# Attention steps in a new order, with probabilities normalised on GpSimd and one output bank for two heads

## The chip, the cores and the metric

The kernel runs on one core of one Trainium2 chip. The metric is the device time of one execution in microseconds (us); for the kernel before it is the median of three runs.

## The reference

One layer: a causal attention with 16 heads over 4 sequences of 1,024 tokens, then a mixture of experts, both with residuals. The change touches the attention alone. Cut to what matters:

```
x = x + attn(layernorm(x))                     # x: 4 x 1024 x 512, f32
  q = rope(rmsnorm((x @ wq), q_norm_w))        # 16 heads of 128
  latent = x @ w_kv_down                       # 128 wide, shared by all heads
  v = latent @ wv
  k = rmsnorm(concat(rope(latent @ w_k_rope), latent @ w_k_nope), k_norm_w)
  scores = where(causal, q @ k.T / sqrt(128), min)
  out = softmax(scores) @ v                    # exp, row sums, division
  return out @ wo
x = x + moe(layernorm(x))                      # 32 experts, 4 per token, and a shared one
```

## The kernel before, in words

Four stages follow each other: weights are split into a high and a low part (`prepare_weights`), then come the attention, the token part of the experts' stage, and the experts. Every f32 product is three matmuls of such parts (`mm3`, line 40).

**Rounds and steps.** The attention (`attention`, from line 254) works on one batch and one pair of heads at a time: 4 x 8 = 32 rounds. A round has 16 steps, one for each of 8 query tiles (widest first, `tile_of`) and 2 heads. The row tile of step u has 1024, 1024, 896, 896, ... 128 key columns. The list of each step is written out by hand in `attention_bodies` (line 184), and every engine walks the same list, in order, with its own share of each item. There are seven such bodies: a prologue, the first round, the first round of a later batch (`batch_start`), the regular round (24 of the 32), the last of a batch (`batch_end`, which also prepares the next batch's x), the last round of all, and a tail.

**Items of a step**, in the order in which a regular round has them:

- `values` (at steps 6, 10, 14 and step 2 of the next round): TensorE multiplies the transposed probabilities of two query tiles and two heads by the latent, into a bank of `misc`; ScalarE (`oT_hi`) and VectorE (`oT_lo`) copy it out in a high and a low part.
- `turn_qk`: four transposes of one projected tile into a bank of `turn`; ScalarE copies the high part, VectorE (`qkT_lo`) the low one.
- `probs`: the transposes of the probabilities of step u - 2, in one or two chunks, each into a bank of `turn`, copied out the same way (`pT_hi`, `pT_lo`).
- `out`: for one query tile, the product with wv @ wo of each head into a bank of `misc` of its own (lines 795 to 804). VectorE multiplies each by its `row_inv` and adds it to `acc` (line 720); one group's reciprocals are made behind its `values` (line 663).
- `project` (at steps 1, 3, 5, 7, 9, 10, 11, 12): 15 matmuls for q and k of one token tile, into a bank of `misc`. ScalarE squares and sums them (line 602). VectorE multiplies by the norm weights into `qk` (line 656), which it does one step later, behind that step's row maximum. GpSimd makes the reciprocal roots (lines 497 and 500), scales (504) and turns (511 to 518).
- `softmax`: VectorE takes the row maximum (line 652), ScalarE the exponential with its row sum, into `probs` (line 559).
- `scores`: TensorE's score matmuls and the mask for step u + 1 (line 829 is the last).

**What orders the work.** All waits are on counting semaphores. `misc` and `turn` have two banks each, used in turn, so each filling waits until the one before the last has been copied out (`free_bank`, `free_turn`). GpSimd takes part in `stats` and `project` only. Its loop is

```
for what, n, back in s:
    if what == "stats":
        ...
    if what == "project":
        at = (r + 1) * TB + n
        ...
        pool.wait_ge(summed, at + 1)
        ...
        pool.wait_ge(misc_free, misc0 + (body.misc["project", n] + 1))
```

and VectorE's part of a projection, `for i in [... body.steps[index - 1] ... if what == "project"]`, stands behind `dve.wait_ge(slot_filled, r * STEPS + (u + 1))`, the scores of its own step. ScalarE does a step's exponentials behind its copies of `probs`, except in steps with `values`, where they come first. SyncE loads the x tiles behind `xn_ready` and stores `acc` behind `misc_free`.

## Time and profile before

| | |
|---|---|
| runs | 4060.69 us median of 3 (4051.83 to 4061.05) |
| profiled execution | 4065.12 us, its span 4063.4 us, mean granted clock 0.961 |
| TensorE, matmuls | 84% of the span busy |
| VectorE, ScalarE, GpSimd | 55%, 42%, 46% |

Every time below comes from this one profiled execution; the median of the runs is 4.4 us under it. In the rows PE is TensorE's matmuls, PEld its weight loads, DVE VectorE, ACT ScalarE, POOL GpSimd and SP SyncE; L720 is line 720 of the kernel before. `at_turn<-at_ident,at_probs` is an instruction that writes `turn` and reads `ident` and `probs`. A matmul's duration includes the way of its last column through the array, so two that follow each other overlap; the time that work takes is read from the starts. The granted clock is given as a share of 2.4 GHz. A windows row has the stretch in us from the span's start, its length, the busy us of PE, PEld, DVE, ACT and POOL with their instructions in brackets, the granted clock, the busy share of the DMA engines and GB/s. A timeline row has its start, its busy time and how many instructions it joins, and in square brackets the idle time before it with what ended it.

### The profile page before, as it was taken

To read this page: it belongs to the slowest core of one execution; us is meant where nothing else is said; L and a number is where in the kernel's file an instruction comes from. 1 tells how busy PE (TensorE), PEld (TensorE's weight loads), DVE (VectorE), ACT (ScalarE), POOL (GpSimd) and SP (SyncE) were. 2 spreads that over 40 slices of the span, in tenths; PEclk is the share of its full clock that TensorE was granted. 3 is DMA by queue.
4 is the path that set the end of the run, shared out by engine and by line. 5 is a ranking of instruction groups with operands and counts; after the bars stand their busy time and mean duration, and the time that the engine had idled before them with its cause. 6 is when DMAs were issued, how large, how long until landed. Compare 5 with 4: busy or idle time off the path is not lost. (4 is left out here: it accounts for less than half of the span.)

```text
span 4063.4 us, 67370 instructions
## 1 busy us (share of the span) xinstructions
PE 3418.7 (84%) x19108; PEld 2767.8 (68%) x19109; DVE 2238.7 (55%) x3946; ACT 1701.9 (42%) x5019; POOL 1886.1 (46%) x3139
## 2 busy tenths in 40 slices
PE   2588888888888888888888888859995899999997
PEld 1477777677777677777677777747773677677775
DVE  3466666666666666666756666655564334343343
ACT  3354544454444444454444454433331333333332
POOL 1444344334433354344343444403333777777773
PEclk6799999999999999999999999979997999999999
DMA  7201000110000111001120100122222566666664
GB/s 293 79 24 37 23 34 33 50 63 34 25 35 34 44 65 37 34 23 36 45 75 25 36 34 23 36 89 84 62 62 65 151 156 158 154 158 158 152 140 68
DMA packets 97046, 297.84 MB, mean 73 GB/s; under 512 B 14561, under 2 KB 15074, under 8 KB 91554
## 3 DMA queue, kind: packets, MB, share of 16 engines
q1 hardware_dynamic: 52290, 193.28, 13.9%
q0 software_dynamic: 44640, 103.18, 12.2%
q8 instruction: 52, 0.85, 0.1%
q14 instruction: 64, 0.52, 0.0%
HBM read 208.99 MB, written 87.43 MB: 73 GB/s over the span
## 5 line engine op out<-in xcount | busy, mean ns | idle before, releaser
L497 POOL TENSOR_TENSOR at_sums_eps<-at_sums,at_att_eps 128x4 f32<-128x4 f32 x256 | 51.2, 200 | 1259.2 <-ACT at_squares L602 1259.2
L652 DVE TENSOR_REDUCE at_minus_max<-at_slot 128x1 f32<-128x512 f32 (+7 forms) x512 | 386.4, 755 | 393.7 <-PE at_slot L829 393.6
L526 ACT ACTIVATE at_pT_hi<-at_turn 128x384 fp32r<-128x384 f32 (+3 forms) x768 | 364.1, 494 | 423.5 <-PE at_turn L792 423.2
L792 PE MATMUL at_turn<-at_ident,at_probs 128*128 128x128 f32 x2304 | 364.5, 278 | 148.9 <-DVE at_qkT_lo L611 115.8
L559 ACT ACTIVATE at_probs<-at_slot,at_minus_max 128x512 f32<-128x512 f32 (+7 forms) x512 | 383.2, 748 | 174.4 <-DVE at_minus_max L652 171.0
L611 DVE TENSOR_TENSOR at_pT_lo<-at_turn,at_pT_hi 128x384 fp32r<-128x384 f32 (+3 forms) x768 | 408.1, 549 | 61.8 <-ACT at_pT_hi L526 54.7
L602 ACT ACTIVATE at_squares<-at_misc 128x128 f32<-128x128 f32 x1024 | 269.5, 278 | 384.6 <-PE at_misc L45 384.6
L720 DVE SCALAR_TENSOR_TENSOR at_acc<-at_misc,at_row_inv,at_acc 128x512 f32<-128x512 f32 x512 | 382.8, 748 | 39.3 <-PE at_misc L45 13.0
L792 PEld LDWEIGHTS at_turn<-at_ident,at_probs 128*128 128x128 f32 x2304 | 258.1, 141 | 181.6 <-DVE at_qkT_lo L611 131.9
L43 PE MATMUL at_misc<-at_wqk_hi,at_xT_hi 128*128 128x256 f32 x1024 | 312.4, 305 | 65.0 <-DVE at_acc L720 62.9
L511 POOL TENSOR_TENSOR at_turned<-at_qk,at_rope 128x64 f32<-128x64 f32 x1024 | 297.4, 322 | 20.1
L45 PE MATMUL at_misc<-at_wqk_hi,at_xT_lo 128*128 128x256 f32 x1024 | 290.1, 283 | 0.0
L44 PE MATMUL at_misc<-at_wqk_lo,at_xT_hi 128*128 128x256 f32 x1024 | 289.7, 283 | 0.0
L611 DVE TENSOR_TENSOR at_oT_lo<-at_misc,at_oT_hi 128x512 fp32r<-128x512 f32 x128 | 88.6, 692 | 359.7 <-ACT at_oT_hi L526 359.7
L504 POOL TENSOR_TENSOR at_qk<-at_qk,at_rstd 128x512 f32<-128x512 f32 x256 | 266.3, 1040 | 40.4 <-DVE at_qk L656 7.9
L1535 POOL DMA_INDIRECT out<-ex_y,ex_token x160 | 254.4, 1590 | 53.4 <-issue 43.7
L43 PE MATMUL at_slot<-at_qkT_hi 128*128 128x512 f32 (+3 forms) x768 | 273.0, 355 | 4.8 <-ACT at_probs L559 3.4
L43 PE MATMUL ex_gate_up<-ex_w_hi,ex_rowsT_hi 128*128 x640 | 267.6, 418 | 8.4 <-DVE ex_rowsT_lo L1614 2.5
L43 PE MATMUL at_misc<-at_wvo_hi,at_oT_hi 128*128 128x512 f32 x512 | 236.9, 463 | 39.1 <-DVE at_acc L720 24.3
L44 PE MATMUL at_slot<-at_qkT_lo,at_qkT_hi 128*128 128x512 f32 (+3 forms) x768 | 268.5, 350 | 0.0
L500 POOL TENSOR_TENSOR at_rstd<-at_sums_eps,at_minus_half 128x4 f32<-128x4 f32 x256 | 259.1, 1012 | 20.1
L43 PEld LDWEIGHTS at_misc<-at_wqk_hi,at_xT_hi 128*128 128x128 f32 x1024 | 195.6, 191 | 106.0 <-DVE at_acc L720 103.0
(269 smaller groups left out, 9329.3 us busy)
## 6 DMA issues: line engine op xcount, KB each, us to landing
ex_w_raw<-in_w SPq DMA_DIRECT2D x32, 1536.0 KB, 7.6
at_wqk_hi<-scratch_w_hi SPq DMA_DIRECT2D x33, 640.0 KB, 4.1
at_wqk_lo<-scratch_w_lo SPq DMA_DIRECT2D x33, 640.0 KB, 5.2
at_wvo_hi<-scratch_w_hi SPq DMA_DIRECT2D x32, 512.0 KB, 3.6
at_wvo_lo<-scratch_w_lo SPq DMA_DIRECT2D x32, 512.0 KB, 4.5
pw_raw<-in_attn_w SPq DMA_DIRECT2D x8, 1280.0 KB, 7.5
at_x_in<-in_x SPq DMA_DIRECT2D x32, 256.0 KB, 2.7
at_acc<-in_x SPq DMA_DIRECT2D x16, 512.0 KB, 5.0
```

Source lines behind the costliest of these rows:

```text
L43: pe.matmul(out, a, b, start=start, stop=False)
L44: pe.matmul(out, a, b_rest, start=False, stop=False)
L45: last = pe.matmul(out, a_rest, b, start=False, stop=stop)
L504: nc.gpsimd.tensor_tensor(tile, tile, rstd[:, n, :].unsqueeze(2).to_broadcast([P, 4, DK]), ALU.mult).then_inc(qk_scaled, 1)
L511: nc.gpsimd.tensor_tensor(turned[:, o, 2 * kind:2 * kind + 2], both[:, 2 * kind:2 * kind + 2], rope[:, o, t, kind].unsqueeze(1).to_broadca ...
L526: nc.scalar.activation(dst, src, ACT.Copy).then_inc(signal, 1)
L559: nc.scalar.activation(probs[:, buffer, at:at + width], slot[:, u % 2, 0:width], ACT.Exp, bias=minus_max[:, u % 2:u % 2 + 1], accum_out=ro ...
L602: last = nc.scalar.activation(squares[:, k, :], bank("project", i)[:, k * DK:(k + 1) * DK], ACT.Square, accum_out=sums[:, i, k:k + 1])
L611: nc.vector.tensor_tensor(dst, src, high, ALU.subtract).then_inc(signal, 1)
L652: nc.vector.tensor_reduce(minus_max[:, one], slot[:, u % 2, 0:width], AXIS_X, ALU.max, negate=True).then_inc(max_ready, 1)
L720: nc.vector.scalar_tensor_tensor(out=acc[:, t, :], in0=bank("out", t, h), scalar=row_inv[:, column:column + 1], in1=acc[:, t, :], op0=ALU. ...
L792: last = nc.tensor.transpose(into[:, k - blocks[0], :], probs[:, buffer, at + k * P:at + (k + 1) * P], ident[:])
```

## The change

The order of a step becomes `turn_x`, `turn_qk`, `values`, `out`, `probs`, ..., `late_out`, `project`, `softmax`, `scores`: `values` go behind `turn_qk`, and of each two `out` items one goes ahead of `probs` and one behind it. The reciprocal of a step's row sum is made in the next step, behind its row maximum, one column at a time. GpSimd then multiplies that step's probabilities by it, in place in SBUF, where it comes to the next step's `softmax` item; the transposes of `probs` wait for that product instead of for the exponential. With rows that are normalised already, both heads' `out` products accumulate in one bank, and VectorE adds that bank to `acc` once. GpSimd also takes over the normalising of x (`normal`) from VectorE. In the last rounds of batches the items for x move to other steps. The core of the diff:

```diff
-    outs_at = {8: [7], 9: [6], 12: [5], 13: [4], 15: [3, 2], 16 + 4: [1], 16 + 5: [0]}
+    outs_at = {8: [7], 13: [5], 15: [3], 16 + 4: [1]}
+    late_outs_at = {8: [6], 13: [4], 15: [2], 16 + 4: [0]}
...
-    stats_at = {0: [0, 1], 1: [2], 2: [3], 3: [4, 5], 4: [6], 5: [7]}
+    stats_at = {0: [0, 1], 1: [2], 2: [3], 3: [4], 4: [5], 5: [6], 6: [7]}
+    turn_x_at = {2: [0], 3: [2], 4: [3], 5: [4], 6: [5], 7: [6], 8: [7]}
+    last_turn_x_at = {2: [1]}
+    lat_at, turn_lat_at = {5: [1], 9: [0]}, {6: [1], 10: [0]}
...
         for u in range(STEPS):
-            step = softmax(u, after)
+            step = []
             if fresh:
                 step += [("stats", k, 0) for k in stats_at.get(u, [])]
                 step += [("normal", k, 0) for k in stats_at.get(u - 1, [])]
+                step += [("turn_x", k, 0) for k in turn_x_at.get(u, [])]
             if heads:
                 step += [("turn_qk", i, 0) for i in (late_turn_qk_at if fresh else turn_qk_at).get(u, [])]
-            if fresh:
-                step += [("turn_lat", n, 0) for n in {7: [1], 9: [0]}.get(u, [])]
+            step += values(u, after) + outs(u, after, outs_at)
             if u >= 2:
                 step.append(("probs", u - 2, 0))
             elif after:
                 step.append(("probs", u - 2 + STEPS, 1))
...
-            step += [("out", t, 0) for t in outs_at.get(u, [])]
-            if after:
-                step += [("out", t, 1) for t in outs_at.get(u + STEPS, [])]
+            step += [("late_" + what, t, back) for what, t, back in outs(u, after, late_outs_at)]
             if heads:
                 step += [("project", i, 0) for i in (late_project_at if fresh else project_at).get(u, [])]
             if split and u == 3:
...
                 if body is batch_start and index == 0:
                     for g in range(GROUPS - 1, 0, -1):
                         load_acc(b, g)
-                if body is batch_start and index == 6:
+                if body is batch_start and index == 5:
                     load_acc(b, 0)
...
         def _(pool):
...
+                    if what == "softmax" and (n or body is not first_round):
+                        u = n - 1 if n else STEPS - 1
+                        done = r * STEPS + n
+                        buffer, at = probs_place(u)
+                        width = (tile_of(u) + 1) * P
+                        pool.wait_ge(inv_ready, done)
+                        nc.gpsimd.tensor_tensor(probs[:, buffer, at:at + width], probs[:, buffer, at:at + width],
+                                                row_inv[:, u:u + 1].to_broadcast([P, width]), ALU.mult) \
+                            .then_inc(probs_ready, 1)
+                    if what == "normal":
+                        pool.wait_ge(ln_rstd_ready, b * TB + n + 1)
+                        if n >= 2:
+                            pool.wait_ge(turn_filled, turn0 + (body.turns["turn_x", n - 2] + 1))
+                        nc.gpsimd.tensor_scalar(xn[:, n % 2, :], x_in[:, n % X_STAGES, :], mean_var[:, n, 0:1],
+                                                ln_rstd[:, n:n + 1], ALU.subtract, ALU.mult).then_inc(xn_ready, 1)
                     if what == "project":
                         at = (r + 1) * TB + n
...
         def _(act):
...
-                valued = of("values")
-                if valued:
-                    exponentials()
...
                 for i, _ in of("turn_qk"):
                     cols = slice((TB - 1 - i) * P, (TB - i) * P)
                     turn_is_filled("turn_qk", i)
                     high(qkT_hi[:, :, cols], turn_bank("turn_qk", i), turn_hi)
...
+                late = of("values") + of("out")
+                if late:
+                    exponentials()
                 for u, _ in of("probs"):
...
-                if not valued:
+                if not late:
                     exponentials()
...
+                for n, back in of("values"):
+                    act.wait_ge(misc_filled, misc0 + (body.misc["values", n] + 1))
+                    high(oT_hi[:, n % 2, :], bank("values", n), oT_hi_done)
...
         def _(dve):
...
                     nc.vector.tensor_reduce(minus_max[:, one], slot[:, u % 2, 0:width], AXIS_X, ALU.max,
                                             negate=True).then_inc(max_ready, 1)
+                    if u or body is not first_round:
+                        before = slice(u - 1, u) if u else slice(STEPS - 1, STEPS)
+                        dve.wait_ge(exp_done, r * STEPS + u)
+                        nc.vector.reciprocal(row_inv[:, before], row_sum[:, before]).then_inc(inv_ready, 1)
                 for i in [n for what, n, _ in (body.steps[index - 1] if index else []) if what == "project"]:
                     dve.wait_ge(summed, (r + 1) * TB + (i + 1))
...
+                        nc.vector.tensor_tensor(acc[:, t, :], bank("out", t), acc[:, t, :], ALU.add) \
+                            .then_inc(misc_free, 1)
...
-                for n, back in of("values"):
-                    groups = (r - back) * GROUPS + n
-                    dve.wait_ge(oT_hi_done, groups + 1)
-                    low(oT_lo[:, n % 2, :], bank("values", n), oT_hi[:, n % 2, :], misc_free)
-                    mine = slice(GROUP * n, GROUP * n + GROUP)
-                    nc.vector.reciprocal(row_inv[:, mine], row_sum[:, mine]).then_inc(inv_ready, 1)
...
-                    for h in range(2):
-                        column = 2 * (TB - 1 - t) + h
-                        dve.wait_ge(misc_filled, misc0 + (body.misc["out", t, h] + 1))
-                        if h:
-                            dve.wait_ge(misc_free, misc0 + body.misc["out", t, h])
-                        nc.vector.scalar_tensor_tensor(out=acc[:, t, :], in0=bank("out", t, h),
-                                                       scalar=row_inv[:, column:column + 1], in1=acc[:, t, :],
-                                                       op0=ALU.mult, op1=ALU.add).then_inc(misc_free, 1)
...
         def _(pe):
...
                     if what == "probs":
-                        pe.wait_ge(exp_done, (r - back) * STEPS + (n + 1))
+                        pe.wait_ge(probs_ready, (r - back) * STEPS + (n + 1))
...
-                            mm3(nc.tensor, free_bank("out", n, h), (oT_hi[:, o, cols], oT_lo[:, o, cols]),
-                                (wvo_hi[:, h, :], wvo_lo[:, h, :]), signal=misc_filled)
+                            mm3(nc.tensor, into, (oT_hi[:, o, cols], oT_lo[:, o, cols]),
+                                (wvo_hi[:, h, :], wvo_lo[:, h, :]), start=h == 0, stop=h == 1,
+                                signal=misc_filled if h else None)
```

## Rows read from the trace of the kernel before

**Rows 1.** Windows: stretch, length, PE, PEld, DVE, ACT, POOL busy, clock, DMA, GB/s.

```profile
1000.00:1200.00 200.00, 176.32 (x1106) 147.31 (x1104) 121.60 (x206) 98.26 (x352) 88.09 (x198) 1.00 0.10 34
```

**Rows 2.** TensorE's waits in the attention stage: total us, times, longest us.

```profile
PE at_turn L792 <- DVE at_qkT_lo L611: 115.8, 87, 2.2
...
PE at_misc L43 <- DVE at_acc L720: 99.0, 152, 0.9
```

**Rows 3.** TensorE's timeline of one regular round: start us, us, instructions [idle before].

```profile
1030.62 0.61 PE L792 MATMUL at_turn<-at_ident,at_probs 128*128 128x128 f32 x4
...
1055.14 0.28 PE L792 MATMUL at_turn<-at_ident,at_probs 128*128 128x128 f32 x1
...
1058.31 0.48 PE L43 MATMUL at_misc<-at_pT_hi,at_lat_hi 128*128 128x512 f32 x1
...
1059.46 1.03 PE L792 MATMUL at_turn<-at_ident,at_probs 128*128 128x128 f32 x8
...
1061.56 0.23 PE L829 MATMUL at_slot<-at_mask_b,at_ident_b 128*128 128x128 bf16 x1
...
1066.70 0.61 PE L764 MATMUL at_turn<-at_ident,at_qk 128*128 128x128 f32 x4
...
1067.14 0.60 PE L792 MATMUL at_turn<-at_ident,at_probs 128*128 128x128 f32 x4
...
1069.41 0.48 PE L43 MATMUL at_misc<-at_wvo_hi,at_oT_hi 128*128 128x512 f32 x1
...
1070.89 0.39 PE L43 MATMUL at_slot<-at_qkT_hi 128*128 128x512 f32 x1
...
1078.09 0.48 PE L43 MATMUL at_misc<-at_pT_hi,at_lat_hi 128*128 128x512 f32 x1
...
1083.42 0.60 PE L764 MATMUL at_turn<-at_ident,at_qk 128*128 128x128 f32 x4
...
1131.80 0.28 PE L792 MATMUL at_turn<-at_ident,at_probs 128*128 128x128 f32 x1
```

**Rows 4.** VectorE's timeline in the same round, at the start of step 2.

```profile
1058.54 1.09 DVE L652 TENSOR_REDUCE at_minus_max<-at_slot 128x1 f32<-128x896 f32 x1 [1.75 <-PE at_slot L829]
...
1059.55 0.68 DVE L656 TENSOR_TENSOR at_qk<-at_misc,at_norm_rows 128x512 f32<-128x512 f32 x1
```

**Rows 5.** GpSimd's timeline, last rope instructions of two projections and one scaling.

```profile
1035.60 0.32 POOL L518 TENSOR_TENSOR at_qk<-at_turned 128x64 f32<-128x64 f32 x1
...
1060.35 1.04 POOL L504 TENSOR_TENSOR at_qk<-at_qk,at_rstd 128x512 f32<-128x512 f32 x1
...
1062.99 0.32 POOL L518 TENSOR_TENSOR at_qk<-at_turned 128x64 f32<-128x64 f32 x1
```

**Rows 6.** Groups by line, VectorE and GpSimd, whole span: busy us, mean ns of one.

```profile
L720 DVE SCALAR_TENSOR_TENSOR at_acc<-at_misc,at_row_inv,at_acc 128x512 f32<-128x512 f32 x512 | 382.8, 748 | 39.3 <-PE at_misc L45 13.0
...
L694 DVE TENSOR_SCALAR at_xn<-at_x_in,at_mean_var,at_ln_rstd 128x512 f32<-128x512 f32 x32 | 16.6, 535 | 0.2 <-POOL at_ln_rstd L490 0.2
...
L504 POOL TENSOR_TENSOR at_qk<-at_qk,at_rstd 128x512 f32<-128x512 f32 x256 | 266.3, 1040 | 40.4 <-DVE at_qk L656 7.9 <-POOL at_rstd L500 0.4
...
L516 POOL TENSOR_TENSOR at_qk<-at_turned 128x64 f32<-128x64 f32 x256 | 82.0, 320 | 20.0
...
L1544 POOL TENSOR_TENSOR ex_w_lo<-ex_w_raw,ex_w_hi x31 | 211.0, 6807 | 8.9 <-ACT ex_w_hi L1594 8.4
```

**Rows 7.** DMA issues on the page: KB each, us to landing.

```profile
ex_w_raw<-in_w SPq DMA_DIRECT2D x32, 1536.0 KB, 7.6
```

**Rows 8.** TensorE's timeline in the last round of a batch.

```profile
731.78 1.51 PE L770 MATMUL at_turn<-at_ident,at_xn 128*128 128x128 f32 x8 [3.61 <-DVE at_pT_lo L611]
...
735.46 1.30 PE L792 MATMUL at_turn<-at_ident,at_probs 128*128 128x128 f32 x8
```

**Rows 9.** The same stretch by windows, columns as in rows 1.

```profile
732.60:733.20 0.60, 0.60 (x5) 0.60 (x4) 0.54 (x3) 0.45 (x1) 0.07 (x1) 0.50 0.00 0
...
736.20:736.80 0.60, 0.56 (x6) 0.32 (x3) 0.59 (x1) 0.44 (x1) 0.00 (x0) 1.00 0.84 160
```

More of the change, by code:

```diff
@@ L153, in __init__ @@
                     self.misc[what, n] = len(self.misc)
-                if what == "out":
-                    for h in range(2):
-                        self.misc[what, n, h] = len(self.misc)
-                if what in ("turn_qk", "turn_x", "turn_lat"):
+                if what in ("out", "late_out"):
+                    self.misc["out", n] = len(self.misc)
+                if what in ("turn_qk", "turn_lat"):
                     self.turns[what, n] = len(self.turns)
+                if what in ("turn_x", "last_turn_x"):
+                    self.turns["turn_x", n] = len(self.turns)
                 if what == "probs":
@@ L232, in body @@
         return Body(steps)
-    first_steps = [[("stats", 0, 0), ("stats", 1, 0), ("normal", 0, 0), ("turn_x", 0, 0)]]
-    for k in range(1, TB):
-        step = [("stats", k + 1, 0)] if k + 1 < TB else []
-        first_steps.append(step + [("normal", k, 0), ("turn_x", k, 0)])
+    first_steps = [[("stats", 0, 0), ("stats", 1, 0), ("normal", 0, 0)]]
+    for k in range(TB):
+        step = [("stats", k + 2, 0)] if k + 2 < TB else []
+        step += [("normal", k + 1, 0)] if k + 1 < TB else []
+        first_steps.append(step + [("turn_x", k, 0)])
     first_steps.append([("lat", 1, 0), ("project", 0, 0)])
@@ L244, in attention_bodies @@
     tail_steps = []
-    for u in range(6):
-        step = softmax(u, True)
+    for u in range(5):
+        step = values(u, True) + outs(u, True, outs_at)
         step += [("probs", u - 2 + STEPS, 1)] if u < 2 else []
-        tail_steps.append(step + [("out", t, 1) for t in outs_at.get(u + STEPS, [])])
+        tail_steps.append(step + [("late_" + what, t, back) for what, t, back in outs(u, True, late_outs_at)])
     return (Body(first_steps), body(False, True, False, True), body(True, True, False, True),
@@ L442, in step @@
                         load_wqk((r + 2) % PAIRS if static else sp.snap((r + 2) % PAIRS))
-                    if what == "out":
-                        done = body.misc["out", n, 1] + 1
+                    if what in ("out", "late_out"):
+                        done = body.misc["out", n] + 1
                         ended = b - 1 if body is batch_end or body is batch_start else B - 1
@@ L521, in _ @@
             run(pool, step)
+            pool.wait_ge(inv_ready, B * PAIRS * STEPS)
+            buffer, at = probs_place(STEPS - 1)
+            nc.gpsimd.tensor_tensor(probs[:, buffer, at:at + P], probs[:, buffer, at:at + P],
+                                    row_inv[:, STEPS - 1:STEPS].to_broadcast([P, P]), ALU.mult) \
+                .then_inc(probs_ready, 1)
         @block.scalar
@@ L561, in exponentials, with turned_x @@
                                              accum_out=row_sum[:, u:u + 1]).then_inc(exp_done, 1)
-                valued = of("values")
-                if valued:
-                    exponentials()
-                for n, back in valued:
-                    act.wait_ge(misc_filled, misc0 + (body.misc["values", n] + 1))
-                    high(oT_hi[:, n % 2, :], bank("values", n), oT_hi_done)
+                def turned_x(kind):
+                    for k, _ in of(kind):
+                        cols = slice(tile_in(k) * P, (tile_in(k) + 1) * P)
+                        turn_is_filled("turn_x", k)
+                        high(xT_hi[:, :, cols], turn_bank("turn_x", k), turn_hi)
+                turned_x("turn_x")
                 for i, _ in of("turn_qk"):
@@ L679, in step @@
                             pT_hi[:, there, at:at + P], turn_lo)
+                for n, back in of("values"):
+                    dve.wait_ge(oT_hi_done, (r - back) * GROUPS + (n + 1))
+                    low(oT_lo[:, n % 2, :], bank("values", n), oT_hi[:, n % 2, :], misc_free)
+                for n, _ in of("turn_lat"):
+                    turn_is_high("turn_lat", n)
+                    nc.vector.tensor_copy(lat_raw[:, n * GT + 2:n * GT + 4, :], turn_bank("turn_lat", n)[:, 2:4, :]) \
+                        .then_inc(turn_lo, 1)
+                turned_x("last_turn_x")
                 for k, _ in of("stats"):
@@ L794, in step @@
                             last.then_inc(turn_filled, 1)
-                    if what == "out":
+                    if what in ("out", "late_out"):
                         g = n // 2
@@ L799, in step @@
                         pe.wait_ge(misc_free, misc0 + (body.misc["values", GROUPS - 1 - g] + 1))
+                        into = free_bank("out", n)
                         for h in range(2):
```

74 lines of the change are left out of this document (32 added, 42 removed).

## The prediction

> **What bounds the kernel now.** I first read where the time is. The diff touches only the attention stage; in 200 us cut out of it TensorE is busy 176.3 of 200 us at a granted clock of 1.00, the full 2.4 GHz, and GpSimd 88.1 [rows 1]. So TensorE sets the pace and idles 12%. Then I read the waits, for what ends that idle time: the reader is to see that the largest are transposes of probabilities that wait for qkT_lo (115.8 us), and products that wait for VectorE's additions to acc (99.0 us) [rows 2]. Third comes TensorE's timeline of one regular round, for the order of the work. Step 1 of a round starts at 1055.14 and that of the next at 1131.80, so a round takes 76.7 us [rows 3] and 32 of them 2,450 of the span. Of a round at 88.2% busy 67.6 us are work. The drain of the last matmul before a wait counts as busy; with some dozen waits of 0.2 us that is 2.4, so a round without waits would be near 65.2.
>
> Last I read the chain that the diff puts the probabilities behind. Step 1 projects tile 0 and then scores step 2; TensorE reaches step 2 at 1058.31 [rows 3]. VectorE can reduce those scores only now (1058.54) and only then multiplies the projection into qk (1059.55) [rows 4]; GpSimd scales it at 1060.35 and ends the last rope instruction at 1062.99 + 0.32 = 1063.31 [rows 5]. **The rope of a projection thus ends 5.0 us after TensorE has begun the next step.** With the narrow scores of step 11 the start is 1030.62 [rows 3] and the end 1035.60 + 0.32 = 1035.92 [rows 5], 5.3 us. Today nobody waits for it: turn_qk comes three steps later.
>
> **The change, part by part.**
>
> *One bank for both heads, plain addition.* VectorE loses 512 scaled additions of 748 ns (382.8 us) [rows 6] and gets 256 additions of the same tile, at most 748 each; it gains 512 reciprocals of one column. It is no bound now, so its busy time is off the path, but for the place of the reciprocal ahead of qk (below). That reciprocal waits for the exponential of the step before, with qk and all copies queued behind it; the row maximum of that exponential is a whole step older, so I price the wait at 0, and at a late one all of it would add to the rope wait. What TensorE gains is a wait: a project no longer stands behind the second of two additions. That is inside the 9.1 to 11.5 us per round that all waits hold.
>
> *New order.* values and out now stand between turn_qk and probs, so the wait for qkT_lo gets cover: the work is 1.48 us for two heads' out (1069.41 to 1070.89) or 5.33 for values(0) (1078.09 to 1083.42) [rows 3]. The evictions follow in the same order on ScalarE and VectorE, and exponentials go ahead of them in such steps, so neither falls behind. All that could be won here is the same 11.5 us per round.
>
> *Normalising x on GpSimd.* 32 tiles, 535 ns each on VectorE [rows 6]; on GpSimd no more than L504's 1,040 for as many columns. Between a loss of 17 us and a gain of 17 I take 0, for the prologue waits on x, and the other three batches are priced below. SyncE's loads of x follow xn as before; the load of acc group 0 moves a step earlier, to where the earlier out(0) stores it.
>
> *Normalising probabilities on GpSimd.* 512 multiplications in place. The nearest row is L504, a product with a broadcast operand: 1,040 ns for 512 columns; L516 has 320 for 64 [rows 6]. That is 0.22 us + 1.6 ns per column: 1.86 for 1024 columns, 1.66, 1.45, 1.25, 1.04, 0.83 for 128 fewer each. The other bound is L1544, two full operands, 6,807 ns [rows 6] for 1,536 KB [rows 7], which is 3,072 columns, so 2.2 ns per column. I take the first, being of the same form. The Trainium skill ("GPSIMD Engine Reference", 3.1) has 4,497 ns for 2,048 columns with two inputs and tells one to keep such work on VectorE; by its rate a 1024 wide product would take 2.25 us, some 3 us more per round and 85 in all. The trace bears its rate out for L1544 and not for L504.
>
> *The wait it adds.* GpSimd walks a step's list in order, and in that list project stands ahead of softmax. So in a step with a project the multiplication of the step before is queued behind the whole rope, and TensorE wants that result in the very next step. The added wait is: rope end (5.0 after a wide score, 5.3 after a narrow one) + multiplication + 0.2 for the reciprocal now ahead of qk and the hand-over (0.12 between the product into qk and L504 [rows 4, 5]), less TensorE's work ahead of probs. That work is 1.15 for values(3) (1058.31 to 1059.46), 0.44 for turn_qk (1066.70 to 1067.14), and out and values as above [rows 3]; values(1) with six blocks of eight I put at 4.0.
> - step 2: 5.0 + 1.86 + 0.2 - 1.15 = 5.9
> - step 4: 5.0 + 1.66 + 0.2 - 0.44 - 1.48 = 4.9
> - step 6: 5.0 + 1.45 + 0.2 - 0.44 - 5.33 = 0.9
> - step 8: 5.3 + 1.25 + 0.2 - 0.44 - 1.48 = 4.8
> - step 10: 5.3 + 1.04 + 0.2 - 0.44 - 4.0 = 2.1
> - step 11: 5.3 + 1.04 + 0.2 - 0 = 6.5
> - step 12: 5.3 + 0.83 + 0.2 - 0.44 = 5.9
> - step 13: 5.3 + 0.83 + 0.2 - 0.44 - 1.48 = 4.4
>
> Together 35.4 us per round. In the other steps the multiplication has a whole step of cover. Some 2 us of other waits stay: out(3) in step 15 comes right behind values(2), and step 0 is short.
>
> *TensorE's clock.* Waits that long have a second price. At 731.78 TensorE went on after a wait of 3.61 us [rows 8], and the granted clock was then 0.50, that is 1.2 GHz; it was 1.00 again after a stretch of full work [rows 9]. Eight transposes and a score of 896 columns took 3.7 us there (731.78 to 735.46) [rows 8], against 2.2 (1059.46 to just past 1061.56) at full clock [rows 3]: 1.5 us lost. Six of the waits are longer than that one: 9.0 us per round. The bounds are 0 and all the work behind those waits at half speed: 2.2 in step 2, where a probs and a score follow, up to some 3.3 with an out or a project between them, 2.7 in the mean, 16 for six.
>
> *Sum.* A regular round: 65.2 + 35.4 + 2 + 9.0 = 111.6 against 76.7, 34.9 more. Of 32 rounds 28 have this schedule (24 regular, the first, three batch starts): 977 us. Three batch ends have their projects in steps 7 to 13, and stats and normalising ahead of the multiplication in steps 0 to 7: seven rope waits of 5 and six clock losses make 45, bounds 25 and 65: 135. The last round has no project: 0. The profiled execution took 4065.1 us (its span and 1.7 around it), 4.4 above the median of the runs: 4065 + 977 + 135 = 5177, taken as 5175.
>
> **The rivals.**
> - *The waits alone.* The clock costs nothing: 102.6 us per round, 725 for 28, and 105 for the batch ends: 4895. For it: regular rounds have waits of up to 2.2 us and are granted 1.00 [rows 1, 2]. Against it: what the clock did in [rows 9]. The Trainium skill ("TensorE: Matmul & The Clock Gate", Part 1) advises to model the ramp as under 1% of a span, which is this case or at most 41 us above; no other stretch here shows waits this dense. 0.13.
> - *Half clock all through.* The next wait comes before the clock is back, so all 16 us behind the waits are lost, and the multiplications go at L1544's rate (3 us more): 121.6 per round, 1,257 for 28, 195 for the batch ends: 5520. For it: steps 11 to 13 each have under 4 us of work between waits. Against it: the clock came back within one such stretch [rows 9]. 0.10.
> - *Faster.* The multiplication is not late, because GpSimd gets to it ahead of the rope. The point that decides is step 2: 1.15 us behind the score of step 1 the 1024 columns must be done. Then all waits but 2 us go: 67.2 per round, 9.5 less in 31 rounds, 3770. For it: exponentials of tile 0 end well before, and GpSimd is idle over half of the time [rows 1]. Against it: its queue is in order and project is listed first. 0.04.
> - *No difference*: waits won and added cancel. That takes 11 us of rope waits and not 35. 0.01.
>
> **How the numbers follow.** My forecast has 0.72. From no clock loss to full loss it reaches from 4895 to 5500 by itself; the range 4870 to 5480 leaves out the faster case and most of the slowest. About 0.3% is what a measurement of this kernel can tell from no change; slower by more than that are all cases but two: 0.95, within it 0.01, faster 0.04.
>
> **What would show it.** TensorE's transposes L792 should wait for GpSimd's new multiplication, some 8 times and 35 us per round, with GpSimd's rope rows directly ahead of it; the waits for qkT_lo and acc nearly gone; a round near 112 us; GpSimd's multiplications near 1.86 us at 1024 columns; the granted clock of the stage clearly under 1.00. The prediction is wrong if that wait is under 5 us per round, which would mean that GpSimd is not held by the rope; it is off in size if the clock stays at 1.00 or if a multiplication takes over 2.3 us.

## The result, and the profile after

The changed kernel takes **5263.09 us** (median of 4 runs, 5262.05 to 5264.78) against 4060.87 (4 runs, 4051.83 to 4067.54): a ratio of 1.2963 with a 95% interval of 1.2937 to 1.2988. The forecast was 5175, from 4870 to 5480. The profiled execution took 5263.12, span 5261.4.

TensorE in the 200 us of [rows 1], same columns, and in 200 us of regular rounds only, for the first stretch now lies for the most part in a round that ends a batch:

```profile
1000.00:1200.00 200.00, 135.47 (x684) 114.58 (x682) 76.74 (x145) 65.44 (x208) 91.88 (x142) 0.80 0.13 45
1400.00:1600.00 200.00, 138.22 (x742) 118.68 (x743) 73.28 (x147) 65.94 (x230) 88.95 (x160) 0.83 0.07 24
```

In regular rounds TensorE's busy time fell from 176 to 138 us, and its clock from 1.00 to 0.83. In the same 200 us GpSimd is busy hardly longer than before, and is idle over half of the time. So it isn't the bound; what it does is late. TensorE's waits name it, here over the whole span:

```profile
PE at_turn L818 <- POOL at_probs L505: 1059.2, 290, 6.8
PE at_turn L796 <- POOL at_xn L512: 102.7, 23, 22.8
```

The kernel before had this one for x:

```profile
PE at_turn L770 <- DVE at_xn L694: 38.3, 8, 20.4
```

The waits for qkT_lo and for acc of [rows 2], 214.8 us, are all but gone. With waits this long beside them, that doesn't yet show what the new order is worth; experiments 3 and 8 do. In their place stand 1059.2 us at the transposes of probabilities, for L505, the new multiplication, and for x 64.4 us more than before. TensorE's timeline of one round of the regular schedule shows where the former are, the waits being in the brackets; the last two rows are step 1 of the next two rounds:

```profile
1264.23 0.32 PE L818 MATMUL at_turn<-at_ident,at_probs 128*128 128x128 f32 x1 [0.36 <-POOL at_probs L505]
...
1267.59 0.48 PE L43 MATMUL at_misc<-at_pT_hi,at_lat_hi 128*128 128x512 f32 x1
...
1274.57 1.96 PE L818 MATMUL at_turn<-at_ident,at_probs 128*128 128x128 f32 x8 [5.67 <-POOL at_probs L505]
...
1289.98 1.75 PE L818 MATMUL at_turn<-at_ident,at_probs 128*128 128x128 f32 x7 [4.60 <-POOL at_probs L505]
...
1305.18 0.87 PE L818 MATMUL at_turn<-at_ident,at_probs 128*128 128x128 f32 x6 [0.46 <-POOL at_probs L505]
...
1316.76 1.32 PE L818 MATMUL at_turn<-at_ident,at_probs 128*128 128x128 f32 x5 [4.44 <-POOL at_probs L505]
...
1330.98 0.65 PE L818 MATMUL at_turn<-at_ident,at_probs 128*128 128x128 f32 x4 [1.91 <-POOL at_probs L505]
...
1341.51 1.11 PE L818 MATMUL at_turn<-at_ident,at_probs 128*128 128x128 f32 x4 [5.99 <-POOL at_probs L505]
...
1352.31 0.90 PE L818 MATMUL at_turn<-at_ident,at_probs 128*128 128x128 f32 x3 [5.76 <-POOL at_probs L505]
...
1362.74 0.90 PE L818 MATMUL at_turn<-at_ident,at_probs 128*128 128x128 f32 x3 [4.36 <-POOL at_probs L505]
...
1378.00 0.33 PE L818 MATMUL at_turn<-at_ident,at_probs 128*128 128x128 f32 x1 [0.36 <-POOL at_probs L505]
...
1490.67 0.33 PE L818 MATMUL at_turn<-at_ident,at_probs 128*128 128x128 f32 x1 [0.36 <-POOL at_probs L505]
```

The block counts tell the steps: one block is tile 0 (step 1 of a round), eight are tile 7 (step 2), seven step 4, and so on to three in steps 12 and 13. Nine waits for L505 make 33.5 us in this round. Step 1 to step 1 is 113.8 us in it, the second of its batch, and 112.7 in the next; most rounds take 112.6, where [rows 3] had 76.7. Rounds are measured from step 0 to step 0 below, which is as long.

Why L505 is late is read on the two engines that feed it. VectorE and GpSimd at the start of the same step 2, which TensorE reached at 1267.59; compare [rows 4] and [rows 5]:

```profile
1267.82 1.09 DVE L683 TENSOR_REDUCE at_minus_max<-at_slot 128x1 f32<-128x896 f32 x1 [2.43 <-PE at_slot L857]
1268.83 0.15 DVE L688 RECIPROCAL at_row_inv<-at_row_sum 128x1 f32<-128x1 f32 x1
1268.90 0.67 DVE L691 TENSOR_TENSOR at_qk<-at_misc,at_norm_rows 128x512 f32<-128x512 f32 x1
```

```profile
1269.65 1.04 POOL L526 TENSOR_TENSOR at_qk<-at_qk,at_rstd 128x512 f32<-128x512 f32 x1 [0.52 <-DVE at_qk L691]
...
1272.27 0.32 POOL L540 TENSOR_TENSOR at_qk<-at_turned 128x64 f32<-128x64 f32 x1
1272.55 3.74 POOL L505 TENSOR_TENSOR at_probs<-at_probs,at_row_inv 128x1024 f32<-128x1024 f32 x2
```

L505 follows the last rope instruction without a gap, at 1272.55, 5.0 us after TensorE's 1267.59. Its divisor had been ready since the step before, at 1265.2. The row holds two multiplications; TensorE goes on at 1274.57, with the end of the first.

The price of the new instructions, in the view of [rows 6]:

```profile
L505 POOL TENSOR_TENSOR at_probs<-at_probs,at_row_inv 128x1024 f32<-128x1024 f32 x64 | 119.9, 1892 | 1.7 <-DVE at_row_inv L688 1.7
...
L505 POOL TENSOR_TENSOR at_probs<-at_probs,at_row_inv 128x512 f32<-128x512 f32 x64 | 66.5, 1038 | 2.8 <-DVE at_row_inv L688 2.8
...
L512 POOL TENSOR_SCALAR at_xn<-at_x_in,at_mean_var,at_ln_rstd 128x512 f32<-128x512 f32 x32 | 66.5, 2081 | 0.0
```

GpSimd's old instructions didn't get slower beside them: the scaling of a projection took 1,040 ns before and takes 1,039.

And the clock behind the waits of steps 2 and 4, in the view of [rows 9]:

```profile
1274.50:1280.50 6.00, 5.93 (x24) 5.34 (x25) 3.22 (x6) 2.28 (x4) 1.79 (x1) 0.50 0.00 0
1280.50:1281.50 1.00, 1.00 (x10) 1.00 (x10) 0.84 (x2) 0.85 (x2) 0.00 (x0) 0.99 0.00 0
...
1289.90:1294.10 4.20, 4.12 (x14) 3.55 (x15) 1.16 (x2) 1.09 (x2) 1.58 (x1) 0.50 0.00 0
1294.10:1295.50 1.40, 1.40 (x11) 1.21 (x10) 0.74 (x2) 0.00 (x0) 0.00 (x0) 0.98 0.00 0
```

TensorE is busy all of that time, and at half speed: 5.9 us behind the wait of step 2, 4.1 behind that of step 4.

Last, the rounds that end a batch are longer by more than a regular one. Their first and last rows (tile 0), before the change and after:

```profile
721.39 0.28 PE L792 MATMUL at_turn<-at_ident,at_probs 128*128 128x128 f32 x1
...
822.84 0.28 PE L792 MATMUL at_turn<-at_ident,at_probs 128*128 128x128 f32 x1
```

```profile
990.24 0.28 PE L818 MATMUL at_turn<-at_ident,at_probs 128*128 128x128 f32 x1
...
1148.29 0.28 PE L818 MATMUL at_turn<-at_ident,at_probs 128*128 128x128 f32 x1
```

That is 101.5 and 158.1 us: 56.6 more, and 55 to 57 at the other two batch ends. **So the 1202 us are** 28 rounds of 35.9 (1005), three batch ends (168) and 17 in the prologue, whose last transposes of xn come at 150.51 us instead of at 133.50: 1190. Most of the rest is in the two rounds behind each batch end, which take 113.8 to 114.0.

### The profile page after: what moved, and what is told of

Same layout as the page of the kernel before. It is cut to its first block and busy times, and to the rows that moved or that the text cites. A ratio compares the mean times of both kernels' runs of the same rounds, so it can differ in the third digit from the quotient of the medians.

```text
span 5261.4 us, 67690 instructions
## 1 busy us (share of the span) xinstructions
PE 3786.3 (72%) x19108; PEld 3124.4 (59%) x19109; DVE 2070.0 (39%) x4042; ACT 1728.0 (33%) x5019; POOL 2519.1 (48%) x3683
## 5 line engine op out<-in xcount | busy, mean ns | idle before, releaser
L818 PE MATMUL at_turn<-at_ident,at_probs 128*128 128x128 f32 x2304 | 476.0, 349 | 1061.4 <-POOL at_probs L505 1059.2
L818 PEld LDWEIGHTS at_turn<-at_ident,at_probs 128*128 128x128 f32 x2304 | 337.8, 178 | 1151.1 <-issue 786.6
L505 POOL TENSOR_TENSOR at_probs<-at_probs,at_row_inv 128x1024 f32<-128x1024 f32 (+1 forms) x511 | 580.4, 1147 | 411.0 <-DVE at_row_inv L688 411.0
L586 ACT ACTIVATE at_probs<-at_slot,at_minus_max 128x512 f32<-128x512 f32 (+7 forms) x512 | 380.2, 743 | 102.5 <-DVE at_minus_max L683 99.4
L43 PE MATMUL at_misc<-at_wqk_hi,at_xT_hi 128*128 128x256 f32 x1024 | 362.5, 354 | 2.1 <-DVE at_latT_lo L642 2.1
L44 PE MATMUL at_misc<-at_wqk_lo,at_xT_hi 128*128 128x256 f32 x1024 | 338.7, 331 | 0.0
L45 PE MATMUL at_misc<-at_wqk_hi,at_xT_lo 128*128 128x256 f32 x1024 | 337.9, 330 | 0.0
L43 PE MATMUL at_slot<-at_qkT_hi 128*128 128x512 f32 (+3 forms) x768 | 302.6, 394 | 1.8 <-DVE at_qkT_lo L642 1.4
L43 PE MATMUL at_misc<-at_wvo_hi,at_oT_hi 128*128 128x512 f32 x512 | 274.1, 535 | 31.8 <-DVE at_oT_lo L642 29.4
L526 POOL TENSOR_TENSOR at_qk<-at_qk,at_rstd 128x512 f32<-128x512 f32 x256 | 266.1, 1039 | 52.8 <-DVE at_qk L691 24.1
L45 PE MATMUL at_slot<-at_qkT_hi,at_qkT_lo 128*128 128x512 f32 (+3 forms) x768 | 283.7, 369 | 0.0
L45 PE MATMUL ex_gate_up<-ex_w_hi,ex_rowsT_lo 128*128 x640 | 252.0, 394 | 0.0
```

What stands on the lines that cost most here:

```text
L43: pe.matmul(out, a, b, start=start, stop=False)
L44: pe.matmul(out, a, b_rest, start=False, stop=False)
L45: last = pe.matmul(out, a_rest, b, start=False, stop=stop)
L505: nc.gpsimd.tensor_tensor(probs[:, buffer, at:at + width], probs[:, buffer, at:at + width], row_inv[:, u:u + 1].to_broadcast([P, width]), ...
L586: nc.scalar.activation(probs[:, buffer, at:at + width], slot[:, u % 2, 0:width], ACT.Exp, bias=minus_max[:, u % 2:u % 2 + 1], accum_out=ro ...
L818: last = nc.tensor.transpose(into[:, k - blocks[0], :], probs[:, buffer, at + k * P:at + (k + 1) * P], ident[:])
```

## The experiments

The theory: GpSimd takes its list in order, with the rope of a projection ahead of the multiplication that TensorE wants first; each long wait costs a second time through the clock. The rivals: the multiplication itself is too slow; the division costs wherever it is done; the new order is at fault; the clock costs nothing. All eleven kernels are derived from the changed one, and times are medians of 4 or 5 runs.

### 1. The multiplication ahead in the list of the same step

```diff
-                for what, n, back in s:
+                for what, n, back in sorted(s, key=lambda item: item[0] != "softmax"):
```

> GpSimd takes each step's multiplication of probabilities ahead of everything else in that step's list; nothing else differs from the changed kernel. Theory (the multiplication is late because it is queued behind the rope of a projection): the queue now holds it behind the rope of the step before only, which ends 5.0 to 5.3 us into the step, so it is due in the next step with most of a step of cover. The waits at the transposes of probabilities go from some 37 us per round to about 11 (3.8 + 1.5 + 1.8 + 3.1 + 1.3 where steps with projections follow one another), a round takes 79 to 80 us and the kernel 4130 to 4200. Rival A (any place ahead of the rope will do): all these waits go, a round takes 67 us and the kernel about 3800. Rival B (the queue on GpSimd is not the cause, the multiplication itself or its late reciprocal is): the waits stay and so does 5263.

Measured: **4202.47 us**, ratio to before 1.035 (1.0333 to 1.0367). First the two rows that bound a round, then TensorE's waits within it, then a wait with GpSimd's row behind it:

```profile
1038.34 0.28 PE L818 MATMUL at_turn<-at_ident,at_probs 128*128 128x128 f32 x1
...
1116.78 0.28 PE L818 MATMUL at_turn<-at_ident,at_probs 128*128 128x128 f32 x1
```

```profile
PE at_turn L818 <- POOL at_probs L505: 10.1, 6, 3.5
```

```profile
1050.80 1.97 PE L818 MATMUL at_turn<-at_ident,at_probs 128*128 128x128 f32 x8 [3.52 <-POOL at_probs L505]
```

```profile
1048.49 0.32 POOL L540 TENSOR_TENSOR at_qk<-at_turned 128x64 f32<-128x64 f32 x1
1048.77 3.53 POOL L505 TENSOR_TENSOR at_probs<-at_probs,at_row_inv 128x1024 f32<-128x1024 f32 x2
```

One line moved, not one instruction less, and 1061 us come back. The round is 78.4 us and its waits 10.1, where 79 to 80 and 11 were expected; rival A's 67 and rival B's 5263 are out. The kernel's time is 2 us above the range expected. What is left shows the queue once more: the multiplication is now behind the rope of the step before, and the wait stands one step later, before the second group of eight blocks.

### 2. The projection one step later on GpSimd

```diff
-                for what, n, back in s:
+                for what, n, back in [item for item in s if item[0] != "project"] + (
+                        [item for item in body.steps[index - 1] if item[0] == "project"] if index else []):
```

> GpSimd does the scaling and rope of a projection one step later, behind that step's multiplication of probabilities (VectorE already multiplies the projection into qk one step later). Theory (queue behind the rope): only a backlog of steps 13 to 15, some 2.5 us per round, stays; a round takes about 70 us, the kernel 3865 plus up to 40 for batch ends, the granted clock is back near 1.00 in the attention stage. If turn_qk now comes too early for the deferred rope, a wait of turn_qk for the rope appears in its place, at most 1 us at each of 8. Rival B (not the queue): no change from 5263.

Measured: **3937.06 us**, ratio 0.9697 (0.968 to 0.9713). A round, the 200 us of [rows 1], and TensorE's wait for qk over the whole span:

```profile
1018.88 0.28 PE L819 MATMUL at_turn<-at_ident,at_probs 128*128 128x128 f32 x1
...
1087.77 0.28 PE L819 MATMUL at_turn<-at_ident,at_probs 128*128 128x128 f32 x1
```

```profile
1000.00:1200.00 200.00, 190.28 (x1212) 163.72 (x1211) 125.34 (x246) 111.56 (x383) 145.03 (x255) 1.00 0.10 35
```

```profile
PE at_turn L791 <- POOL at_qk L541: 107.9, 101, 4.3
```

With all 512 multiplications still on GpSimd at the same price, a round takes 68.9 us and TensorE is busy 190 of 200 us. GpSimd has 145 of 200 us to do and keeps up. The wait that takes the place of the old ones is turn_qk for the later rope, as expected. The time is 32 us above the 3905 at most that was expected; experiment 9 finds more than that in x.

### 3. The new order without the division

```diff
-                        pe.wait_ge(probs_ready, (r - back) * STEPS + (n + 1))
+                        pe.wait_ge(exp_done, (r - back) * STEPS + (n + 1))
...
-                            mm3(nc.tensor, into, (oT_hi[:, o, cols], oT_lo[:, o, cols]),
-                                (wvo_hi[:, h, :], wvo_lo[:, h, :]), start=h == 0, stop=h == 1,
-                                signal=misc_filled if h else None)
+                            mm3(nc.tensor, free_bank("out", n, h), (oT_hi[:, o, cols], oT_lo[:, o, cols]),
+                                (wvo_hi[:, h, :], wvo_lo[:, h, :]), signal=misc_filled)
```

with the scaled additions of before on VectorE, and GpSimd's multiplication left out.

> The new order and the normalising of x on GpSimd stay; the division of probabilities is undone: GpSimd doesn't multiply, TensorE waits for the exponential only, each head's output has its own bank and VectorE scales it while adding, as before the change. Theory (the multiplication on GpSimd is the whole loss; order wins a part of the 11.5 us of waits per round): faster than before by 0 to 10 us per round, less 25 to 60 us for x on GpSimd at batch ends: 3780 to 4100. Rival A (the new order is itself a part of the loss): over 4100, with waits for banks or for oT_lo that the kernel before had not. Rival B: near 5263, which would mean that the multiplication is innocent.

Measured: **3909.01 us**, ratio 0.9624 (0.9608 to 0.964). The order isn't a loss; it is a gain of 3.8%, with x still on GpSimd.

### 4. The division on VectorE

```diff
                         nc.vector.reciprocal(row_inv[:, before], row_sum[:, before]).then_inc(inv_ready, 1)
+                        buffer, at = probs_place((u - 1) % STEPS)
+                        width = (tile_of((u - 1) % STEPS) + 1) * P
+                        dve.wait_ge(inv_ready, r * STEPS + u)
+                        nc.vector.tensor_scalar(probs[:, buffer, at:at + width], probs[:, buffer, at:at + width],
+                                                row_inv[:, before], None, ALU.mult).then_inc(probs_ready, 1)
```

and GpSimd's multiplication left out.

> The multiplication of probabilities runs on VectorE behind its reciprocal, instead of on GpSimd; all else as in the changed kernel. Theory (the loss is GpSimd's queue, not the division as such): VectorE's scaling took 0.54 us for 512 columns in the rows at hand, so 0.3 to 1.1 us per step and some 10 us per round, on an engine with 33 of 77 us free; each comes right at the start of a step and is due in the next. The waits for the multiplication all but go; VectorE's evictions come up to 1.1 us later and give some waits of under 1 us: a round of 68 to 75 us, 3820 to 4050 for the kernel. Rival A (VectorE becomes the bound): waits for qkT_lo, oT_lo and acc grow by the 10 us per round that it gained, 77 to 80 us, 4070 to 4200. Rival B (the division is the loss wherever it runs): above 4800.

Measured: **3909.91 us**, ratio 0.9632 (0.9616 to 0.9648), level with experiment 3. The division itself is not the loss.

### 5. The clock: the wait filled with work

```diff
+                    if what == "probs" and not back and n in (0, 2, 6, 9, 10, 11) and body in (
+                            first_round, batch_start, regular):
+                        pe.wait_ge(exp_done, r * STEPS + (n + 2))
+                        for k in range(FILL):
+                            nc.tensor.matmul(slot[:, (n + 1) % 2, 0:BANK], down_hi[:, k % DC, :],
+                                             down_hi[:].rearrange("p c n -> p (c n)"), start=True, stop=True)
                     if what == "probs":
                         pe.wait_ge(probs_ready, (r - back) * STEPS + (n + 1))
```

> The changed kernel, with 14 extra products of 512 columns on TensorE ahead of the transposes of probabilities in steps 2, 4, 8, 11, 12 and 13 of the rounds with early projections. They go to scores that nobody reads any more, and fill the wait with work (some 3 us each time) instead of removing it. Theory (each of these waits has a second price, the clock afterwards, 9 us per round as predicted): the end of the multiplication stays where it is, the granted clock of the stage goes from 0.80 to near 1.00, a round from 113.3 to 102 to 105 us, the kernel to 4950 to 5050, although TensorE does more. Rival A (the clock costs nothing that the waits do not absorb): 5263 within 0.5%. Rival B (the extra work delays the scores): over 5300.

Measured: **5065.00 us**, 198 less than the changed kernel and 15 above the upper end expected. The clock came back only in part: 0.94 in 200 us of regular rounds (from 2000), which take from 103.7 to 107.1 us. Rivals A (5263) and B are out, but the size wasn't settled, so the waits were filled further:

```diff
-FILL = 14
+FILL = {0: 22, 2: 22, 6: 17, 8: 6, 9: 21, 10: 24, 11: 20}
```

> As the kernel with 14 extra products ahead of the six long waits, whose rounds took 103.7 us where the granted clock came to 0.97 and 105 to 107 where it did not, but with as many as the wait that was left there can hold: 22, 22, 17, 6, 21, 24 and 20 in steps 2, 4, 8, 10, 11, 12 and 13. Theory (the clock behind the waits costs some 9 us and more per round, and 14 products filled it in part only): the granted clock of the stage near 1.00, a round of 100 to 103.7, the kernel 4930 to 5010. Rival A (14 had already bought all that the clock costs; the difference between rounds has another cause): 5065 within 0.5%. Rival B (the products now outlast the wait): the waits for the multiplication vanish and the kernel takes over 5065.

Measured: **4939.05 us**, 324 less than the changed kernel. A round, a stretch of 200 us, and a part of TensorE's timeline:

```profile
2038.63 0.28 PE L825 MATMUL at_turn<-at_ident,at_probs 128*128 128x128 f32 x1
...
2140.04 0.28 PE L825 MATMUL at_turn<-at_ident,at_probs 128*128 128x128 f32 x1
```

```profile
2000.00:2200.00 200.00, 190.39 (x1097) 159.77 (x1098) 85.34 (x168) 77.00 (x264) 97.81 (x172) 1.00 0.07 24
```

```profile
2012.11 5.71 PE L817 MATMUL at_slot<-at_down_hi 128*128 128x512 f32 x24
2017.98 0.55 PE L825 MATMUL at_turn<-at_ident,at_probs 128*128 128x128 f32 x3 [0.16 <-POOL at_probs L506]
```

24 products that nobody reads take the place of a wait of 5.76 us, and the three transposes behind them 0.55 us, where they took 0.90. The clock is 1.00 and the round 101.4: **11.2 us per round is what the half clock cost**, at the least, since products that outlast their wait would hide a part of it; 28 x 11.2 = 314 of the 324 us. TensorE's busy share of this stretch (190 of 200 us) is that of experiment 2, in a kernel that is 1002 us slower: a busy share doesn't say that the work is useful.

### 6. A multiplication of 128 columns only

```diff
-                        width = (tile_of(u) + 1) * P
+                        width = P
```

The other columns stay undivided, so that this kernel is of use for its time alone.

> The changed kernel, in which GpSimd multiplies only the first 128 columns of each tile of probabilities; the other columns stay undivided. Theory (of the wait, the multiplication itself is the smaller part, the place in the queue the larger): the six long waits and the two short ones become shorter by 1.50, 1.26, 0.46, 0.85, 0.64, 0.64, 0.43 and 0.43 us (the measured 1892, 1680, 1468, 1252, 1038 and 825 ns less 399 at each), 6.2 us per round; 28 rounds and 8 us at each of three batch ends make 198 less: 5065, with waits of 2 to 5 us left in place, 27 us per round. Rival A (the multiplication's own time is what TensorE waits for): 4200 or below. Rival B (all of the wait is rope and the multiplication is beside it): 5263.

Measured: **4956.23 us**, 307 less, where 198 were expected; the waits for L505 still make 843.0 us of the span. 102.47 us from the start of one of its rounds (regular ones take 102.4 to 102.5), in windows and waits:

```profile
1179.93:1282.40 102.47, 75.15 (x420) 64.67 (x420) 43.20 (x84) 38.85 (x132) 37.91 (x88) 0.88 0.07 24
```

```profile
PE at_turn L818 <- POOL at_probs L505: 26.4, 8, 5.6
```

The waits fell from 33.5 to 26.4 us, near the 6.2 expected. A regular round fell by 10.2, and the clock rose as well (0.82 in the round shown of the changed kernel, 0.88 here): the other 3.1 us are put down to that second price, which the expectation left out. The verdict stands: a multiplication of 0.4 us is late too, so its own time is the smaller part.

### 7. and 8. x on VectorE again, in the versions of experiments 4 and 3

```diff
-                        nc.gpsimd.tensor_scalar(xn[:, n % 2, :], x_in[:, n % X_STAGES, :], mean_var[:, n, 0:1],
-                                                ln_rstd[:, n:n + 1], ALU.subtract, ALU.mult).then_inc(xn_ready, 1)
...
+                    nc.vector.tensor_scalar(xn[:, k % 2, :], x_in[:, k % X_STAGES, :], mean_var[:, k, 0:1],
+                                            ln_rstd[:, k:k + 1], ALU.subtract, ALU.mult).then_inc(xn_ready, 1)
```

with the waits ahead of it moved along.

> As the kernel with the multiplication on VectorE (3909.9 us), and x is normalised on VectorE again. Theory: GpSimd's 2.08 us for a tile of x against VectorE's 0.54 costs 1.54 us for each tile where TensorE waits for it, in the prologue (8 tiles, 15.6 us between the last of them in the two traces) and at three batch ends (16 waits of some 4 us): TensorE's waits for xn are 114.7 us in that kernel and 38.3 in the kernel before, so 60 to 76 us less: 3835 to 3850. Rival A (at batch ends something else is late right behind x, so only the prologue comes back): 3890. Rival B (VectorE, now with both, becomes late): over 3910.

> The new order alone: division behind the output product as before the change (two banks, scaled additions), and x normalised on VectorE as before the change. Theory (the order is worth the 7.9 us per round by which the round of the new order with division behind, 68.8, is under 76.7; 28 to 31 rounds): 3815 to 3850, and as fast within 0.5% as the version that divides on VectorE and accumulates both heads in one bank, which would mean that the shared bank brings nothing once the order is right. Rival A (the shared bank brings something): this one is slower by 1% or more. Rival B (the order brings nothing by itself): near 4060.

Measured: **3836.12 us**, ratio 0.9443 (0.943 to 0.9456), for the division on VectorE, and **3839.38**, 0.9453 (0.9437 to 0.9468), for the order alone. Both beat both kernels. In each pair x is worth 70 to 74 us. And between the two lies 0.1%, inside their intervals: once the order is right, the shared bank and the multiplication that it asks for bring nothing that can be measured; the bank wasn't timed without that multiplication. Why is in TensorE's waits in the 200 us from 2000, of which the largest are, the shared bank first and two banks second:

```profile
PE at_turn L813 <- DVE at_qkT_lo L622: 3.7, 6, 0.8
```

```profile
PE at_misc L43 <- DVE at_qk L672: 4.0, 9, 0.6
```

A round of the second one:

```profile
2071.53 0.28 PE L811 MATMUL at_turn<-at_ident,at_probs 128*128 128x128 f32 x1
...
2140.29 0.28 PE L811 MATMUL at_turn<-at_ident,at_probs 128*128 128x128 f32 x1
```

No wait for acc is among its waits: with values and out placed apart, a project no longer stands behind two additions. The shared bank removes a wait that the order had removed, and pays VectorE 0.29 to 0.75 us for each multiplication.

### 9. x on VectorE alone, and with experiment 2

The edit of experiments 7 and 8, on the changed kernel itself:

> The changed kernel with one part undone: x is normalised on VectorE, as before. Theory (the prediction's 86 us of error is x on GpSimd at 2.08 us a tile, in the prologue and at the three batch ends, and 1 to 2 us per round): 15.6 us in the prologue and 10 to 20 at each batch end come back: 5263 - 45 to 75 = 5190 to 5220; a regular round stays at 112.6. Rival A (at batch ends the multiplication's wait simply takes the place of the one for x): 5247. Rival B (no part of it): 5263.

Measured: **5199.16 us**, 63.9 less. A batch's last round:

```profile
971.90 0.28 PE L818 MATMUL at_turn<-at_ident,at_probs 128*128 128x128 f32 x1
...
1112.95 0.28 PE L818 MATMUL at_turn<-at_ident,at_probs 128*128 128x128 f32 x1
```

141.1 us instead of 158.1, and 49 less in the three batch ends together. The prologue's last transposes of xn come at 131.70 us, 18.8 earlier. Regular rounds stay at 112.6. The profiled execution, from which these are, is the fastest of the four (5187.73 to 5200.24). On top of experiment 2:

> As the kernel in which GpSimd does a projection one step later (3937 us), and x is normalised on VectorE again. Theory (x on GpSimd costs the same 70 to 74 us there as in the two pairs measured: 3909.9 to 3836.1 and 3909.0 to 3839.4): 3860 to 3870, some 0.7% over the version that multiplies on VectorE, from 0.4 us per round of waits of turn_qk for the later rope. Rival (GpSimd, with 145 of 200 us busy, had x in its way at batch ends, so more comes back): 3835 to 3850.

Measured: **3865.85 us**, ratio 0.9524 (0.9508 to 0.954), as expected. So even with every multiplication left on GpSimd the change is 4.8% faster than before, if the rope gives way and x stays on VectorE; it is 0.8% behind the division on VectorE. The wait that differs most is that of turn_qk for the rope, seen in experiment 2: 105.1 us over the span, against 49.5 there.

## Why the prediction was right, step by step

- **New order** (at most 11.5 us per round): right. Experiment 8 has it alone: 3839.38, and rounds of 68.8 us; 7.9 x 28 = 221 us, all of the gain of 221.5.
- **One bank:** the gain was put inside those 11.5 us and the reciprocal's wait at 0. Both hold: VectorE is idle for 0.0 us ahead of the 511 reciprocals of L688, and experiments 7 and 8 show that bank and multiplication together add nothing to the order.
- **Price of a multiplication:** right; measured 1.892, 1.680, 1.468, 1.252, 1.038 and 0.825 us in the order of the prediction's list. L1544's 2.2 ns per column was the wrong neighbour.
- **The wait it adds:** measured step by step 5.67, 4.60, 0.46, 4.44, 1.91, 5.99, 5.76, 4.36, together 33.2 where 35.4 was forecast. The mechanism, the steps and the sizes are right, and experiments 1, 2 and 6 show that the place in the queue is the cause.
- **Clock:** 9.0 per round, bounds 0 to 16; experiment 5 shows 11.2. The price of 1.5 us per wait came from one stretch of a batch end, and was a smaller case than these. There the clock was still near 1.00 for 0.8 us after TensorE had gone on at 731.78, and 0.50 for 3.3 us:

```profile
731.80:732.60 0.80, 0.80 (x6) 0.62 (x7) 0.80 (x2) 0.15 (x1) 0.00 (x0) 0.99 0.00 0
732.60:735.90 3.30, 3.30 (x14) 2.70 (x13) 2.45 (x6) 1.04 (x2) 0.74 (x2) 0.50 0.00 0
```

  In the changed kernel it was 0.50 already when TensorE went on, and stayed so for 5.9 us behind step 2, 4.1 behind step 4 and 3.1 to 4.7 behind the other four. The term was mis-sized by 2.2 x 28 = 62 us.
- **x on GpSimd:** *taken as 0 between a loss and a gain of 17*. This step failed: 2.08 us per tile was outside its bound of 1.04, and experiment 9 gives 64 us, as do TensorE's waits for xn (102.7 against 38.3). The row taken as a bound, L504, is a product with a broadcast operand; the instruction is a subtraction and a product with two scalars per partition in one, and took twice as long.
- **Batch ends:** 45 more at each was forecast; without x (experiment 9) it is 141.1 - 101.5 = 39.6.
- **Sum:** 62 for the clock, 64 for x, -34 for the rest of a round (101.4 at full clock instead of 102.6, 28 times) and -16 for the batch ends make 76 of the 86 us between the sum of 5177 and the result. So the forecast came closer than its terms: two that were too low are partly offset by two that were too high, which is luck.
- **Two figures that don't come out:** at 2.2 ns per column the eight products of the list take 1.3 us more per round than by L504's form, 37 in all, and not 3 and 85; and full loss of the clock makes 5177 + 7 x 28 + 20 x 3 = 5433, and not 5500. The first is part of the rival *half clock all through*; neither is a term of the forecast.

Of the rivals, *the waits alone* was wrong as a forecast, but right as a part: with the clock held up in 28 of the 32 rounds, 4939, of which 64 are x, against its 4895. The Trainium skill ("TensorE: Matmul & The Clock Gate", Part 1) advises to model the ramp as under 1% of a typical kernel span. That is said of the ramp when a kernel starts; carried over to the clock behind every wait, as this rival has it, it doesn't hold: experiment 5's 324 us are 6.2% of this span, and the measurement decides. *Half clock all through* is out by the windows: 1.00 came back between waits. *Faster* asked for GpSimd to reach the multiplication ahead of the rope; experiments 2 and 9 built that, and it comes to 3866. The rival's 3770 was too low: it had 67.2 us per round, where 68.9 were found.

## What to carry to other kernels

An engine that is idle half of the time can still be the one all others wait for: ask where in its queue a new instruction stands, what its queue does at the moment the result is wanted, and move what has more slack behind it. Price a stall on TensorE twice, for the wait and for the work behind it at the lower clock. Of a change in several parts, time each alone: here the order was worth -5.5%, the shared bank with a multiplication on VectorE nothing, and the multiplication and x cost time only for the engine and the place they were given.

## What was not expected of the hardware

- Normalising a tile of x took GpSimd 2081 ns for 512 columns, VectorE 532, while GpSimd's product with a broadcast operand took 1039 for as many. The Trainium skill ("GPSIMD Engine Reference", 4.1) calls GpSimd roughly at line rate with one input. This instruction has one tensor as its input, besides two scalars per partition, and took 3.9 times as long as on VectorE, so these rows don't agree.
- VectorE's product with one scalar per partition (experiment 7) took 754 ns for 1024 columns and 500 for 512, 2.5 and 2.1 times faster than GpSimd's.
- Products thrown away made the kernel 6.2% faster, from 5263 to 4939 us.
